# A shift by one token in the feed-forward, by DMA into two buffers in place of matmuls and copies

### What does this kernel compute?

```python
def shift_token(t):
    t1, t2 = jnp.split(t, 2, axis=-1)
    t2 = jnp.pad(t2, ((0, 0), (1, 0), (0, 0)))[:, :-1]
    return jnp.concatenate([t1, t2], axis=-1)

def _layer(x, wqkv, qs, ksc, wo, lg, lb, w1, b1, w2, b2):
    ...
    x = x + o @ wo                      # local attention
    h = shift_token(x)
    mu = h.mean(-1, keepdims=True)
    var = h.var(-1, keepdims=True)
    h = (h - mu) / jnp.sqrt(var + 1e-05) * lg + lb
    h = h @ w1 + b1
    a, g = jnp.split(h, 2, axis=-1)
    h = a * jax.nn.gelu(g, approximate=False)
    x = x + h @ w2 + b2
    return x
```

### What does the change do?

For each group three DMAs, issued by SyncE, write `h` straight from `R`: the unshifted half, the shifted half one partition down, and row 127 of the even chunks to row 0 of the odd ones. Row 0 of the even chunks, the first token of a sequence, is set to zero once. There are two `h` buffers, used in turn. The matmuls with `down` and `carry`, their constants and the two ScalarE copies are gone.

```diff
-        h = m.sb("h", [P, FC, C])
+        h = [m.sb(f"h{i}", [P, FC, C]) for i in range(2)]
...
+        moved = [m.sem(f"moved{i}") for i in range(2)]
+        MOVES = 3 * 16
+        cleared_h = m.sem("cleared_h")
...
             @block.sync
             def _(sp):
-                for g in range(NG):
+                def gather(n, g):
+
+                    p, x = g % 2, group(R, g)
+                    sp.wait_ge(at[n].res_rd, 4 * (g + 1))
+                    if g >= 2:
+                        sp.wait_ge(ff[n].hn_rd, g - 1)
+                    elif n == 1:
+                        sp.wait_ge(ff[0].hn_rd, NG - 1 + g)
+                    elif g == 0:
+                        sp.wait_ge(cleared_h, 1)
+                    sp.dma_start(h[p][:, :, 0:HC], x[:, :, 0:HC]).then_inc(moved[p], 16)
+                    sp.dma_start(h[p][1:P, :, HC:], x[0:P - 1, :, HC:]).then_inc(moved[p], 16)
+                    sp.dma_start(h[p][0:1, 1::2, HC:], x[P - 1:P, 0::2, HC:]).then_inc(moved[p], 16)
+
+                def store(g):
                     sp.wait_ge(ff[1].ro_rd, g + 1)
                     sp.dma_start(ov[g], ro[g % 2][:, :, :]).then_inc(out_s[g % 2], 16)
+
+                for g in range(NG):
+                    gather(0, g)
+                for g in range(3):
+                    gather(1, g)
+                for g in range(NG):
+                    if g + 3 < NG:
+                        gather(1, g + 3)
+                    store(g)
...
-                        if u == 5 and last == 2:
-                            shifted(n, 0)
...
-                def shifted(n, g):
-
-                    f = ff[n]
-                    pe.wait_ge(at[n].res_rd, 4 * (g + 1))
-                    at_least(pe, f.h_rd, 2 * g)
-                    x = group(R, g)
-                    moved = sh_ps[:, 0:FC * HC].rearrange("p (c n) -> p c n", c=FC)
-                    pe.matmul(moved, down[:, :], x[:, :, HC:], start=True, stop=False, skip_group_check=True)
-                    pe.matmul(moved[:, 1::2, :], carry[:, :], x[:, 0::2, HC:], start=False, stop=True,
-                              skip_group_check=True).then_inc(f.sh_mm, 1)
-
...
-                            if g + 2 < NG:
-                                shifted(n, g + 2)
...
-                    shifted(n, 1)
...
-                            else:
-                                gather(n, 0)
...
-                def gather(n, g):
-                    f = ff[n]
-                    act.wait_ge(f.sh_mm, g + 1)
-                    at_least(act, f.hn_rd, g)
-                    nc.scalar.copy(h[:, :, HC:], sh_ps[:, 0:FC * HC].rearrange("p (c n) -> p c n", c=FC)).then_inc(f.h_rd, 1)
-                    nc.scalar.copy(h[:, :, 0:HC], group(R, g)[:, :, 0:HC]).then_inc(f.h_rd, 1)
...
-                    gather(n, 1)
...
-                        if g + 2 < NG:
-                            gather(n, g + 2)
-                        elif n == 0 and g == NG - 2:
+                        if n == 0 and g == NG - 2:
                             shift(1, 0)
...
+                for i in range(2):
+                    last = dve.memset(h[i][0:1, 0::2, HC:], 0.0)
+                last.then_inc(cleared_h, 1)
...
-                    dve.wait_ge(f.h_rd, 2 * (g + 1))
+                    dve.wait_ge(moved[g % 2], MOVES * (NG // 2 * n + g // 2 + 1))
```

More of the change, by code:

```diff
@@ L183, in layout_local @@
     band = np.where((j >= i) & (j <= i + 64), 0.0, -1e30).astype(np.float32)
[L184 to L187, removed]
     out = {
@@ L191, in layout_local @@
         "rotary": rotary_tables(),
-        "down": down,
-        "carry": carry,
     }
@@ L2330, in __init__ @@
     def __init__(self, m, n):
-        self.sh_mm, self.h_rd, self.ln_s, self.var_rd = (m.sem(f"{s}{n}") for s in ("sh_mm", "h_rd", "ln_s", "var_rd"))
+        self.ln_s, self.var_rd = (m.sem(f"{s}{n}") for s in ("ln_s", "var_rd"))
         self.rstd_rd, self.hn_rd, self.t_mm, self.fT_sb = (m.sem(f"{s}{n}") for s in ("rstd_rd", "hn_rd", "t_mm", "fT_sb"))
@@ L2344, in __init__ @@
         self.mask = m.sb("mask", [P, 2, 192], BF16)
-        self.down, self.carry = m.sb("down", [P, P]), m.sb("carry", [P, P])
         self.wqkv = [m.sb(f"wqkv{n}", [P, 3 * 512]) for n in range(2)]
@@ L2355, in __init__ @@
         self.x3 = m.sb("x3", [P, NB, 2, C])
-        self.sources = [(self.ident, w["ident"]), (self.identb, w["identb"]), (self.mask, w["band"]),
-                        (self.down, w["down"]), (self.carry, w["carry"])]
+        self.sources = [(self.ident, w["ident"]), (self.identb, w["identb"]), (self.mask, w["band"])]
         for n in range(2):
@@ L2381, in phase_local @@
     ov = out_dram.rearrange("(g c p) n -> g p c n", c=FC, p=P)
-    ident, identb, mask, down, carry, R = t.ident, t.identb, t.mask, t.down, t.carry, t.r
+    ident, identb, mask, R = t.ident, t.identb, t.mask, t.r
     def group(x, g):
@@ L2423, in phase_local @@
         t_ps = [m.ps(f"t{i}") for i in range(2)]
-        sh_ps, ft_ps = qk_ps[:, K, :], qk_ps[:, Q, :]
+        ft_ps = qk_ps[:, Q, :]
         h_ps = s_ps + t_ps
@@ L3007, in norm_stats @@
                     ln.turn(g)
-                    dve.wait_ge(f.h_rd, 2 * (g + 1))
+                    dve.wait_ge(moved[g % 2], MOVES * (NG // 2 * n + g // 2 + 1))
                     for c in range(FC):
-                        ln.mark(dve.bn_stats(stat[:, c, :], h[:, c, :]))
+                        ln.mark(dve.bn_stats(stat[:, c, :], h[g % 2][:, c, :]))
                     ln.settle(apart=True)
@@ L3021, in norm_apply @@
                     for c in range(FC):
-                        ins = dve.tensor_scalar(hn[:, c, :], h[:, c, :], mv[:, c, 0:1], rstd[:, c:c + 1], ALU.subtract, ALU.mult)
+                        ins = dve.tensor_scalar(hn[:, c, :], h[g % 2][:, c, :], mv[:, c, 0:1], rstd[:, c:c + 1], ALU.subtract, ALU.mult)
                     ins.then_inc(f.hn_rd, 1)
```

### Where does the old version spend its time?

How to read it: one execution, slowest core, us unless ns; L and a number is a source line. 1 busy time by engine, 2 the same in 40 slices (tenths; PEclk the granted TensorE clock), 3 DMA queues, 4 the chain that set the end, 5 groups by cost and what they waited for, 6 DMA issues and landing times. The chain is left out here.

```text
span 2485.4 us, 39269 instructions
## 1 busy us (share of the span) xinstructions
PE 1978.3 (80%) x12768; PEld 1081.7 (44%) x12768; DVE 1865.9 (75%) x4488; ACT 1331.7 (54%) x2870; POOL 685.6 (28%) x593
## 2 busy tenths in 40 slices
PE   5778777787378999975950756999999999999985
PEld 2233333333134444432420523565665656565553
DVE  5999999999357777741224686888887688888865
ACT  5675656663024444422432105888786478888731
POOL 1343334423101222222441132333331133333211
PEclk8899889898579999977985877999999999999997
DMA  8000000000101111103334140000000000000000
GB/s 276 3 1 5 5 5 5 0 5 5 52 20 35 38 40 38 44 23 117 128 91 139 49 129 16 1 1 1 1 1 1 1 1 1 1 1 2 1 13 22
DMA packets 84939, 81.86 MB, mean 33 GB/s; under 512 B 12084, under 2 KB 67423, under 8 KB 84000
## 3 DMA queue, kind: packets, MB, share of 16 engines
q1 hardware_dynamic: 80640, 71.29, 9.8%
q0 software_dynamic: 4096, 8.06, 0.9%
HBM read 41.64 MB, written 38.05 MB: 32 GB/s over the span
## 5 line engine op out<-in xcount | busy, mean ns | idle before, releaser
L763 DVE TENSOR_TENSOR_SCAN m_hs<-m_da,m_bu 128x1024 f32<-128x1024 f32 x128 | 304.5, 2418 | 0.3
L460 PE MATMUL m_ps_y_ps<-m_prod,m_ident 128*128 128x512 f32 x512 | 279.4, 674 | 4.9 <-DVE m_prod L773 4.9
L370 POOL TENSOR_TENSOR m_bu<-m_dtu,m_bsb 128x1024 f32<-128x1024 f32 x64 | 151.3, 2364 | 366.5 <-ACT m_bsb L611 244.7
L2790 ACT ACTIVATE l_pe<-l_ps_s,l_nbias,l_qs 128x192 f32<-128x192 f32 (+1 forms) x512 | 244.4, 487 | 14.0 <-DVE l_nbias L2962 12.0
L1298 ACT ACTIVATE a_pt<-a_ps_s 128x1024 f32<-128x1024 f32 x128 | 131.0, 1024 | 209.8 <-PE a_ps_s L1078 209.8
L1411 DVE TENSOR_REDUCE a_mpad<-a_ps_s 128x4 f32<-128x1024 f32 x128 | 156.8, 1225 | 102.1 <-PE a_ps_s L1070 101.0
L1070 PE MATMUL a_ps_s<-a_heads 32*128 32x256 f32 x1024 | 189.8, 446 | 50.4 <-DVE a_mpad L1411 30.8
L1078 PE MATMUL a_ps_s<-a_qm,a_heads 32*128 32x256 f32 x1024 | 185.6, 439 | 1.6 <-ACT a_pt L1298 1.2
L2547 PE MATMUL l_ps_s<-l_kT,l_qT 128*128 128x384 f32 (+1 forms) x512 | 180.4, 434 | 0.0
L620 ACT ACTIVATE m_da<-m_dt,m_a_neg 128x510 f32<-128x510 f32 x256 | 167.9, 714 | 3.3 <-DVE m_hs L763 1.8
L460 PEld LDWEIGHTS m_ps_y_ps<-m_prod,m_ident 128*128 128x128 f32 x512 | 113.4, 222 | 113.9 <-issue 97.8
(11 more groups left out here) (324 smaller groups left out, 4703.0 us busy)
## 6 DMA issues: line engine op xcount, KB each, us to landing
slots<-m_void SPq DMA_DIRECT2D x16, 516.0 KB, 6.2
e_xs<-slots SPq DMA_DIRECT2D x16, 258.0 KB, 2.9
ys<-m_void SPq DMA_DIRECT2D x8, 512.0 KB, 6.7
qk<-a_qk SPq DMA_DIRECT2D x16, 256.0 KB, 2.0
a_heads<-qk SPq DMA_DIRECT2D x64, 64.0 KB
e_w<-in_w SPq DMA_DIRECT2D x16, 256.0 KB, 3.6
e_yy<-ys SPq DMA_DIRECT2D x16, 256.0 KB, 5.4
m_xt<-in_L_attn_x SPq DMA_DIRECT2D x8, 256.0 KB, 3.1
```

Source lines behind the costliest of these rows:

```text
L370: nc.gpsimd.tensor_tensor(bu[s % 4][:, :, :], dtu[p][:, :, :], b2, ALU.mult).then_inc(bu_rd, 1)
L460: last = pe.matmul(y_ps[h][:, :], ident[:, :], prod[s % 2][:, h, :], start=False, stop=(s == NS - 1))
L763: dve.tensor_tensor_scan(hs[s % 2][:, :, :].rearrange("p h t -> p (h t)"), da[s % 4][:, :, :, :].rearrange("p h q t -> p (h q t)"), bu[s % ...
L2790: nc.scalar.activation(pe_[u % 2][:, h, 0:nk], s_ps[u % 2][:, h * 192:h * 192 + nk], ACT.Exp, bias=nbias[:, u % 2, h:h + 1], scale=qs[b % ...
```

### How fast was the old version?

| | us |
|---|---|
| median of 3 runs | 2483.1 |
| lowest and highest run | 2482.94, 2494.69 |
| the profiled execution | 2487.16 |
| its span | 2485.4 |
| TensorE busy | 1978.3 (80%) |
| VectorE busy | 1865.9 (75%) |
| ScalarE busy | 1331.7 (54%) |
| GpSimd busy | 685.6 (28%) |
| mean granted TensorE clock | 0.907 of full |

### Did it help?

About level: a run takes 0.47% less time than it did.

| | before | after |
|---|---|---|
| median, of 7 runs each | 2487.1 us | 2475.98 us |
| lowest and highest | 2482.94, 2494.69 | 2472.78, 2478.77 |
| ratio, 95% interval | | 0.9953 [0.9937, 0.9969] |
| span of the profiled execution | 2485.4 us | 2474.2 us |
| layer 0: GpSimd's first to last power for the norm of h | 62.90 us | 61.75 us |

The account below looks back on a forecast made before the run. TensorE was taken to pace layer 0's feed-forward, VectorE layer 1's. Savings of 3.9 + 0.5 + 4.2 + 1.5 = 10.1 us gave 2473 us, between 2465 and 2480.

Parts of the forecast that it names:

- The 10.1 us: Last stage's feed-forward parts and attention ends: the whole predicted saving, 3.9 + 0.5 + 4.2 + 1.5 us.
- 4.2 us: Layer 1: Gelu freed from the copies, up to 1.39 us a group, counted for half of the groups.
- 3.9 us: Layer 0: shift leaves TensorE's list, 0.65 us in each of six groups inside the loop.
- They should cost nothing: Added transfers: asked for about a group ahead; three times 2.3 us fits a period of 8.9 us.
- The ends of the attention parts: Ends of the attention parts: a copy and a shift also leave ScalarE and TensorE, allowed 1.5 us.
- the two shifts ahead of layer 0's loop: Layer 0, before the loop: two shifts go from TensorE's list, allowed 0.5 us.
- The way to the slower side: Norm's read of h: late pieces make VectorE wait some 2 us in 12 groups, 2497 us; chance of slower 0.05.

### Why was the prediction right on the total, and where it was wrong?

The prediction was 2473 us, with a range of 2465 to 2480 us. The measured 2475.98 us lie in it, at a ratio of 0.9953 [0.9937, 0.9969]. That the total fits this well is in part luck. The 10.1 us were taken off 2483.1 us, the median of three runs of the kernel before, while seven runs gave 2487.1 us. And the terms missed in opposite ways: layer 0 gave less than foretold and layer 1 more, and one statement was wrong.

**The main cause of the outcome is the Gelu of layer 1.** Before the change two ScalarE copies for a later group stood ahead of the second Gelu and waited until VectorE had read the single buffer `h`; VectorE then waited 1.39 us for that Gelu in six groups (the copies waited up to 8.45 us). The kernel before with a second buffer for `h` and nothing else, all matmuls and copies kept, shortened layer 1 from 109.65 to 103.77 us, and the whole change brought it to 103.99 us. The kernel before without the shifting matmuls, with the copies and their wait kept, left layer 1 at 111.43 us, and VectorE still waited 1.42 us a group. So what shortened layer 1 was in the main not the work that the change removes, but the wait that it removes. The whole times say the same: the second buffer alone gave a ratio of 0.9973 to the kernel before, the removed matmuls alone 0.9988, the whole change 0.9953. The layer times are of one profile each, and the clock moves them: in five profiles of kernels without the wait layer 1 took 103.77 to 107.47 us, in the two with it 109.65 and 111.43 us.

**Layer 1 was foretold by the right mechanism, at 4.2 us, and gave 5.66 us.** The prediction said that a group at the full clock would win up to 1.39 us and a group at the half clock nothing, since there VectorE meets the output projection at its end. A group went from 12.38 to 10.9 to 11.1 us at the full clock, and to 12.2 us at the half clock, where the projection took 4.29 us in place of 2.84. The five periods between the first six powers of the final norm, two of them at the half clock, gave 4.4 us (61.66 us before, 57.26 us after), close to the 4.2. The other 1.26 us lie outside of them and were not in that term: 0.91 us ahead of these periods (25.24 to 24.33 us) and 0.35 us behind (22.75 to 22.40 us). With the second buffer alone the parts came otherwise: nothing ahead (25.23 us), and five periods of 55.80 us, with one at the half clock. In all four profiles of kernels with the new transfers the five periods took 57.1 to 57.3 us, with two at the half clock. So the work taken off won something at the start of layer 1 and may have lost as much again to the clock; with a single profile of the second buffer alone this is not shown. The clock also moves the layer as a whole: in a second profile of the changed kernel layer 1 took 107.47 us (2352.45 to 2459.92), only 2.2 us less than before, and 1.7 us of what it took beyond the first profile lie in its second group, at the half clock (8.66 against 6.99 us).

**In layer 0 3.9 us were foretold and 1.15 us measured, and the step that failed is "They should cost nothing", said of the added transfers.** TensorE's list did get shorter by 0.65 us a group: 8.27 us in place of 8.92 us, with the copies kept or gone. But the prediction costed the transfers by the size of a store and by when their data are needed, three times 2.3 us for short pieces, within a period of 8.9 us. It did not ask how long they hold the queue that issues them. The transfer of 127 rows runs, by its count of packets, on one DMA engine, piece by piece, at 16 GB/s for some 8 us, and the issue of the 0.5 KB transfer behind it is held for 7.04 to 7.43 us. SyncE's queue so has a period of 8.97 us in layer 0. In one execution of the changed kernel VectorE waited for `h` 5.3 us in four groups, and layer 0 took 61.79 us; with the 127 rows split into 112 and 15, which spreads them, no issue took over 1.03 us, VectorE never waited for `h`, and layer 0 took 59.37 us, 3.53 us under the 62.90 us of before. That is the 3.9 us of the prediction, less 0.4. So 2.4 us of the gain of layer 0 went to this queue.

In the other execution of the changed kernel the half clock took part of the same 2.4 us: TensorE ran dry for 2.92 us before its second group of transposes (2.28 us before the change, as the shift had filled part of the gap), and the group took 9.43 us where it took 7.87 us at the full clock. This cost nothing on top, as the queue would have taken the time later. Whether the clock falls there is not settled by the idle time alone: of five executions with an idle time of 2.92 or 2.93 us there, the clock fell in three (the changed kernel's first, the one without the shifting matmuls, the split in 64 and 63 rows) and stayed full in two (the changed kernel's second, the split in 112 and 15). What decides it stays open.

**The ends of the attention parts**, with the two shifts ahead of layer 0's loop, were put at 0.5 and 1.5 us. GpSimd's idle time ahead of its first power for the norm of h went from 14.46 to 13.72 us in layer 0 and from 14.47 to 13.97 us in layer 1, 1.24 us in all. With the second buffer alone it stayed at 14.48 and 14.47 us, and without the shifting matmuls it was 13.72 us in both, so here it is work taken off that counts. Another 0.25 us went in each layer between the first two powers (10.75 to 10.50 us). The times at which the layers start tell less: between the last power of layer 0 and the first of layer 1 there are 0.89 us less (402.26 to 401.37 us), but the same stretch took 401.99 us in the second profile and 404.22 us with two buffers alone. Ahead of layer 0 the first power came between 1888.67 and 1897.38 us in the seven profiles here, and in two of the same changed kernel at 1893.20 and 1888.67 us. How much of the 11.1 us between the medians is the change is open by that scatter. One pair of traces places 7.8 us from the first power of layer 0 on, the second profile of the changed kernel 3.6 us, and 2485.44 us as the median of 18 further runs of the kernel before puts the difference at 9.5 us.

**The way to the slower side** that the prediction named, that VectorE would wait 2 us for the pieces in each of twelve groups, was right in kind and at times in size (1.90 us once) but only in the last groups of layer 0. In layer 1 a period is 10.9 us or more, and what the queue does in one, 9.04 us with the store (2406.63 to 2415.67 us), fits.

### What carries over to other kernels?

Where a copy that waits for a buffer stands ahead of a Gelu in an engine's fixed order, the wait passes to whoever needs the Gelu; a second buffer took out all of it (109.65 to 103.77 us), with no work removed. The same wait in layer 0, where TensorE set the pace, was worth nothing (62.90 us with one buffer and with two). Cost a transfer three times over: the time to land, the time that its issue holds the queue, and the number of DMA engines that share its rows. For a shift by one row, 127 rows, the packet counts put that number at one, and two transfers of 112 and 15 rows with the other two took the queue 3.04 us a group (1902.67 to 1905.71 us) where it had taken 8.97.

### What was not expected of the hardware?

- 508 pieces of 256 B took about 8 us as one transfer of 127 rows, and with 112 + 15 rows all 1022 pieces of a group took 2.3 us.
- The hold-up shows at the next instruction, not at the one that causes it: the transfer of 127 rows was issued in 0.69 us, and the 0.5 KB behind it took 7.04 us.
- A shorter list gave TensorE a longer gap (2.92 in place of 2.28 us), and in three of five executions it came back at 1.2 GHz (a granted clock of 0.57 over 4 us in one of them). The Trainium skill says in "TensorE: Matmul & The Clock Gate", section "What's actually happening", that a monitor passes half or all of the clock by how busy the array has lately been; the traces agree in that the half clock stands behind the gaps, though the same gap was twice followed by the full clock.
